# Row products of a recommendation tower: chunk pairs on the two halves of the PE array, in two PSUM banks

### Which function is being tuned?

```python
y = layer_norm(jnp.einsum('bnd,ed->bne', sparse_t, Ws), gs, bs)
y = jnp.einsum('bne,pn->bep', y, Wsi)
y = layer_norm(y, gsi, bsi)
y = jnp.swapaxes(y, 1, 2)
T = jnp.concatenate([x[:, None, :], y], axis=1)
Z = jnp.einsum('bnd,bmd->bnm', T, T)
...
h = jnp.maximum(h @ W_top1 + b_top1, 0.0)
h = jnp.maximum(h @ W_top2 + b_top2, 0.0)
y = h @ W_top3
```

### What was edited?

The two chunks of a pair are multiplied each on its own 64 partitions, with a weight of 64 rows, and their results go to two PSUM banks (even chunks to bank 0, odd ones to bank 1). Each bank holds both quarters in flight, two slots each. The products of a quarter now wait for the scaling of the quarter just before (`ya_done` at `n`), where they waited for that of the quarter before it. The squares are two instructions, one for each bank. On ACT the scaling of a quarter stands ahead of the squares of the next quarter. `rowsT` is no longer zeroed at the start, and only one weight is centred.

```diff
+        ws = col("ws", 0, P)
+        def of_chunk(k, i):
+            return p_ya[i % 2][:, 2 * (k % 2) + i // 2, :]
...
             def project_rows(t, k, n):
...
-                if real(n - 2):
-                    pe.wait_ge(ya_done, n - 1)
+                if real(n - 1):
+                    pe.wait_ge(ya_done, n)
                 for i, c in enumerate(CHUNKS[k % QPB]):
-                    last = pe.matmul(p_ya[k % 2][:, i, :], rowsT[:, k % 2, i // 2, :], ws[i % 2],
+                    half = slice(D * (i % 2), D * (i % 2 + 1))
+                    last = pe.matmul(of_chunk(k, i), rowsT[half, k % 2, i // 2, :], ws[half, :],
                                      start=True, stop=True)
...
             def square_rows(t, k, n):
-                act.activation(sqa[:, k % 2, 0:m, :], p_ya[k % 2][:, 0:m, :], ACT.Square).then_inc(sqa_done, 1)
+                for b in range(2):
+                    r = 2 * (k % 2)
+                    last = act.activation(sqa[:, k % 2, b:m:2, :], p_ya[b][:, r:r + (m + 1 - b) // 2, :], ACT.Square)
+                last.then_inc(sqa_done, 1)
...
             def normalise_rows(t, k, n):
-                    last = act.activation(ya[:, k % 4, i, :], p_ya[k % 2][:, i, :], ACT.Copy,
+                    last = act.activation(ya[:, k % 4, i, :], of_chunk(k, i), ACT.Copy,
...
             def iteration(t):
                     if has(n - LAG_AN):
                         deviation_rows(t, k - LAG_AN, n - LAG_AN)
+                        normalise_rows(t, k - LAG_AN, n - LAG_AN)
                     if has(n - LAG_G) and (k - LAG_G) % 2:
                         evacuate_gram(t, k - LAG_G, n - LAG_G)
                     if has(n - LAG_A):
                         square_rows(t, k - LAG_A, n - LAG_A)
                     if has(n):
                         evacuate_rows(t, k, n)
-                    if has(n - LAG_AN):
-                        normalise_rows(t, k - LAG_AN, n - LAG_AN)
...
-            dve.memset(rowsT[:, :, :, :], 0.0).then_inc(zeroed, 1)
+            dve.memset(xs[:, :], 0.0).then_inc(zeroed, 1)
...
-            centre(col("ws", 0, 2 * P).rearrange("p (g e) -> p g e", g=2), 2, P).then_inc(ws_done, 1)
+            centre(col("ws", 0, P).rearrange("p (g e) -> p g e", g=1), 1, P).then_inc(ws_done, 1)
```

More of the change, by code:

```diff
@@ L108 @@
                   ("mi", NK * NEXT), ("mj", NK * NEXT), ("bs", P), ("ident", P), ("mask", NCOL),
-                  ("wsi", CPB * PR), ("ws", 2 * P)]:
+                  ("wsi", CPB * PR), ("ws", P)]:
     COLS[_name] = (NPAR, _n)
@@ L283, in dlrm @@
         ident = col("ident", 0, P)
-        ws = [col("ws", P * g, P) for g in range(2)]
+        ws = col("ws", 0, P)
+        def of_chunk(k, i):
+            return p_ya[i % 2][:, 2 * (k % 2) + i // 2, :]
         def pack(g):
@@ L929, in layout @@
             mask[:, BDCOL[c] + s - a] = sample == s
-    wsT = np.zeros((P, 2, P), f)
     wst = np.asarray(x["L0_rec_Ws"]).T
-    wsT[:D, 0], wsT[D:, 1] = wst, wst
+    wsT = np.concatenate([wst, wst], axis=0)
     wsiT = np.asarray(x["L0_rec_Wsi"]).T
@@ L960, in layout @@
         "ident": np.eye(P, dtype=f), "mask": mask,
-        "wsi": wsiT[field].transpose(1, 0, 2).reshape(P, CPB * PR), "ws": wsT.reshape(P, 2 * P),
+        "wsi": wsiT[field].transpose(1, 0, 2).reshape(P, CPB * PR), "ws": wsT,
     }
```

### Where does the old version spend its time?

The page is one execution under the profiler, slowest core; times in us unless marked ns, Lnnn a source line. Parts: engine busy times, 40 slices in busy tenths (PEclk is TensorE's granted clock), DMA queues, the critical chain, the costliest instruction groups (busy, mean ns, idle before and its releaser), DMA issues.

```text
span 180.6 us, 5317 instructions
## 1 busy us (share of the span) xinstructions
PE 155.0 (86%) x1986; PEld 132.4 (73%) x1986; DVE 131.0 (73%) x340; ACT 115.9 (64%) x376; POOL 103.0 (57%) x108
## 2 busy tenths in 40 slices
PE   0876889995999798989999988999999789973984
PEld 0336787684448667879999977999999689971972
DVE  2871559986316989997778999966889997676062
ACT  3020466895519999897876879888777786532131
POOL 2787777777777777777777777777774000000000
PEclk9995699999699999999999999999999999999999
DMA  5764534111111111111111111111111000000000
GB/s 188 276 183 148 148 87 140 33 24 32 24 29 25 29 25 29 27 29 27 29 25 32 24 33 27 24 22 29 27 24 22 0 0 4 5 0 0 4 0 0
DMA packets 5365, 8.29 MB, mean 46 GB/s; under 512 B 1889, under 2 KB 2017, under 8 KB 5346
## 3 DMA queue, kind: packets, MB, share of 16 engines
q0 software_dynamic: 3328, 3.41, 10.3%
q1 hardware_dynamic: 2018, 4.62, 7.9%
HBM read 8.02 MB, written 0.00 MB: 44 GB/s over the span
## 4 chain that ended last, share of the span: by engine, by line
PE 38%; POOL 16%; DVE 15%; issue 14%; ACT 12%; DMA 3%; DVEq 0%; ACTq 0%
POOL rows L352 16%; PE p_m L447 10%; PE p_yb L397 9%; PE p_ya L378 6%; DVE yb L725 3%; PE p_m L528 2%; PE p_z L408 2%; ACT ya L596 2%; PE p_m L420 2%; PE p_m L464 2%; ACT sqa L576 2%; PE p_tr L368 1%; DVE va L711 1%; DMA rows<-in_table,idx 1%; DVE zr L755 1%
## 5 line engine op out<-in xcount | busy, mean ns | idle before, releaser
L352 POOL DMA_INDIRECT rows<-in_table,idx x104 | 102.8, 988 | 34.3 <-issue 29.6
L397 PE MATMUL p_yb<-bd,ya 128*128 128x192 f32 (+4 forms) x256 | 41.3, 305 | 0.0
L397 PEld LDWEIGHTS p_yb<-bd,ya 128*128 128x128 f32 x256 | 38.6, 193 | 0.1
L378 PE MATMUL p_ya<-par,rowsT 128*128 128x128 f32 x208 | 32.0, 293 | 6.9 <-ACT ya L596 6.1
L378 PEld LDWEIGHTS p_ya<-par,rowsT 128*128 128x128 f32 x208 | 26.4, 195 | 9.5 <-issue 5.0
L596 ACT ACTIVATE ya<-p_ya,ra 128x128 f32<-128x128 f32 x104 | 30.1, 371 | 1.1 <-DVE ra L718 0.9
L725 DVE SCALAR_TENSOR_TENSOR yb<-p_yb,par,bw 128x512 f32<-128x512 f32 x32 | 23.9, 746 | 5.3 <-PE p_yb L397 5.1
L711 DVE TENSOR_REDUCE va<-sqa 128x3 f32<-128x384 f32 (+1 forms) x32 | 18.5, 579 | 9.7 <-ACT sqa L576 9.7
L582 ACT ACTIVATE sqb<-yb 128x512 f32<-128x512 f32 x32 | 20.2, 632 | 4.2 <-DVE yb L725 4.2
L744 DVE TENSOR_TENSOR tt<-yb,rb 128x512 f32<-128x512 f32 x32 | 22.2, 692 | 0.8
L732 DVE TENSOR_REDUCE vb<-sqb 128x16 f32<-128x512 f32 x32 | 21.0, 658 | 0.0
(11 more groups left out here) (97 smaller groups left out, 181.0 us busy)
## 6 DMA issues: line engine op xcount, KB each, us to landing
rows<-in_table,idx POOLq DMA_INDIRECT x104, 2.5
w1s<-in_w SPq DMA_DIRECT2D x5, 256.0 KB, 4.0
wl<-in_wlin SPq DMA_DIRECT2D x5, 256.0 KB
par<-in_params SPq DMA_DIRECT2D x1, 691.0 KB, 3.9
dense_sb<-in_dense SPq DMA_DIRECT2D x1, 640.0 KB, 5.1
w2s<-in_w SPq DMA_DIRECT2D x1, 512.0 KB, 3.6
ids_sb<-in_ids SPq DMA_DIRECT2D x1, 104.0 KB, 2.1
out_y<-ys SPq DMA_DIRECT2D x1, 2.0 KB
```

The costliest lines, as they stand in the source:

```text
L352: pool.indirect_dma_start(rows[:, j, :], None, table, bass.IndirectOffsetOnAxis(ap=idx[:, CPT * t + j:CPT * t + j + 1], axis=0),).then_inc ...
L378: last = pe.matmul(p_ya[k % 2][:, i, :], rowsT[:, k % 2, i // 2, :], ws[i % 2], start=True, stop=True)
L397: last = pe.matmul(p_yb[k % 2][:, a - lo:b - lo, :], ya[:, kk % 4, i, :], bd[:, r:r + (b - a) * PR], start=(c == parts[0]), stop=(c == par ...
```

### How long did it take before?

| | |
|---|---|
| median of three runs | 182.78 us (180.22 to 184.46) |
| the profiled execution: its time, its span | 182.38 us, 180.6 us |
| mean granted clock of PE | 0.972 |
| PE busy | 155.0 us (86%) |
| DVE busy | 131.0 us (73%) |
| ACT busy | 115.9 us (64%) |
| POOL (gathers) busy | 103.0 us (57%) |

### Faster or slower?

New time over old: 1.575, so slower.

The changed kernel takes 285.62 us (median of four runs, 283.98 to 287.94) against 183.23 us (180.22 to 184.46) for the kernel before: ratio 1.575, 95% interval 1.545 to 1.604. It is far slower, and far slower than forecast. Some runs of a kernel show a lower granted clock and take over 1.5% longer than its fastest run; the ratios leave them out, and where they move a median the text gives the other runs too.

The account below looks back on a forecast made before the run. The pipeline of quarters, 4.32 us each, was taken as the bound; the stricter wait closes a 5.44 us loop, 1.12 more over 30 quarters: 182.8 + 34 - 2 = 215, stated as 214 us, 8 in 10 between 200 and 226.

Parts of the forecast that it names:

- a loop must close within each quarter: Products, squares, row sums, VectorE's other in-order work to the reciprocal, scaling and next products: 5.44 us a quarter, 1.12 more.
- 0.6 us if the halves overlap: Row products on PE: 0.94 us a quarter before, estimated at 0.6 if the two halves overlap.
- the loop was summed at PE's full clock: Loop terms were VectorE's work, scaling, products, squares and hand-overs, 5.44 us a quarter, with no term for the granted clock.
- the forecast, 214: Whole kernel: 182.8 + 34 - 2 = 215, stated as 214 us; slower by over 2% at chance 0.89.
- 5.44 us for the loop: Loop through each quarter: VectorE's 3.63 us plus 1.81, which is 1.12 us more a quarter, 34 us over 30 quarters.
- VectorE's busy time: VectorE's work in the loop: 15.80 and 17.77 us busy in two 20 us stretches, 3.63 us a quarter.
- 1.81: Loop time added to VectorE's work: scaling, products, squares and hand-overs, 2.47 us, less 0.66 of field sums run while waiting.
- what could go further: Back-end pieces on VectorE wait for PE inside the loop, which could make the slowdown larger; no size given.
- 2 us given back in the tail: Emptier tail and smaller preparation give back about 2 us of the whole time.
- scaling early on ACT helps: Placing the scaling early on ACT helps the loop, but VectorE reaches the reciprocal only at its next iteration's head; no size.

Follow-up runs that it names:

- PE kept busy: The whole change plus three extra 128x256 products with unread results at the end of each quarter of PE's loop, against the changed kernel: 250.07 us.
- the shorter loop: The whole change, but with root, reciprocal and scaling right after the same quarter's squares and sums, ahead of field work: 201.89 us, ratio 1.099 to the kernel before.
- the wait alone: The kernel before with only the stricter wait and scaling ahead of the squares on ACT; 128-row products, one bank a quarter, one square instruction: 280.02 us, ratio 1.531.

### Why was the prediction right in its direction and wrong in its size?

**The main cause** is the closed loop that the change makes through every quarter. The kernel before, given only the stricter wait and the order on ACT that the wait needs, took 280.0 us, ratio 1.531 (1.515 to 1.547), while the whole change took 285.6 us. Of those 97.6 us over 182.4 us, the order on ACT alone makes 17.1 (199.55 us), and the wait on top of it 80.5. With wait, halves and banks kept, but the field and back-end work taken out of the loop, the kernel took 201.9 us. Of the way round this loop that ends last more than half is PE's: row products, transposes, field products and back-end products, one after another, then VectorE's and ScalarE's work on them, the reciprocal, the scaling, and the next row products.

**Right: a loop must close within each quarter. Wrong: its path.** The prediction said that products, squares, sums, VectorE's other in-order work, reciprocal and scaling would have to close within one quarter. A loop does: PE's wait for the scaling ahead of the products grew from 6.1 to 71.2 us, and the pace went from 4.32 to 7.47 us a quarter. But the prediction gave PE only the row products in it. VectorE's wait for the field products, 5.1 us before, became 37.5 us, in 30 quarters of 32; and in the chain of work that ended last, from 20 to 244 us, row squares and sums hold 0.3 us and PE's pieces over half. In one turn of 9.77 us row products, transposes, field products and back-end products took 6.81 us of PE, one after another.

**Right: the products.** They were put at 0.6 us if the halves overlap. At full clock four chunks hold PE for 0.64 us (products at 137.65, transposes at 138.29, with PE kept busy), as long as three chunks do (130.95 to 131.59); in the kernel before, four took 1.00 (products at 99.45, transposes at 100.45) and three 0.77 (95.54 and 96.31). The halves do overlap. What this gains is small beside the wait for the scaling. The split squares went from 16.9 to 18.5 us of ACT in all.

The rows that follow these products, two of the kernel with PE kept busy (with its products), then two of the kernel before:

```profile
130.95 0.71 PE L383 MATMUL p_ya<-par,rowsT 64*128 64x128 f32 x6
131.59 0.44 PE L372 MATMUL p_tr<-par,rows 128*128 128x128 f32 x2
...
96.31 0.38 PE L368 MATMUL p_tr<-par,rows 128*128 128x128 f32 x2
...
100.45 0.38 PE L368 MATMUL p_tr<-par,rows 128*128 128x128 f32 x2
```

**Wrong, the largest step: the loop was summed at PE's full clock.** The prediction had no term for the clock; it put this at nothing. PE waited 71.2 / 32 = 2.2 us a quarter; after such a wait, of 2.79 us, it came back at 0.50 of the clock, and not only the products (1.23 us for four chunks, 0.72 at full clock) but the transposes and field products, which VectorE then waits for inside the loop, stretched: 2.34 us against 1.26. With three idle-time products a quarter added on PE, the clock went from 0.77 to 0.965 and the time from 285.6 to 250.1 us (247.8 in the two runs at that clock). So at least about 36 of the 71.6 us between the forecast, 214, and the measured 285.6 hang on the clock; the share may be larger, as the added work isn't free.

**Wrong, the second step: 5.44 us for the loop even at full clock.** With the clock held it was 6.41 us, which the added products lengthen somewhat: they hold 8.8 us of the chain that ended last, over some 30 quarters. VectorE's busy time, 3.63 us in the prediction, was about right (some 3.6: 112.16 us busy in 200, at 6.41 us a quarter). Its wait ahead of the row sums was 2.10 us and not 1.81. And the prediction counted VectorE's other work at its busy time, as if it never waited: it waits for PE's field products (0.39 us a quarter, 1.17 at the lower clock: 37.5 us over 32 quarters) and in the back end, since PE does all that behind the products that open the loop, and ACT puts the field squares ahead of the row root. The prediction named such waits as what could go further, but gave them no price. The sum of terms came out below the mean loop of each kernel with this wait and the long loop, 6.41 us at the least; it was used as the likeliest case.

**Wrong, without weight for the end: 2 us given back in the tail.** The stretch after the last products grew by 3.3 us, and the first products started 0.7 us later.

**Wrong, and unseen: the order on ACT.** The prediction said that scaling early on ACT helps. With the old wait kept, that order alone costs 17.1 us (199.55 us against 182.43), because the next squares now stand behind a scaling that waits for VectorE's reciprocal; DVE's wait for the squares grew from 9.7 to 35.8 us in that kernel. It was in the predicted loop only as a part of the stricter wait.

### What carries over to other kernels?

When a change tightens a wait from two steps back to one, count the whole path round the loop through every in-order engine on it, the one that opens the loop too, with the work of other stages between and ahead of its parts, and with the waits which that work has itself on the engine that opens the loop; the sum of busy times is only a lower bound. If this leaves PE idle for microseconds in each turn, sum its pieces in the loop once at the low clock too. A stage moved earlier on its engine delays what stands behind it, if its input comes late.

### What did the runs show of the hardware?

- More work on PE made the kernel faster: three products of 128x256 a quarter whose results nobody reads, 48.3 us of PE time in all, took 35.6 us off (37.8 in the two runs at a clock of 0.965), with the granted clock at 0.965 instead of 0.77. With them PE's gap at the same place in the loop was 1.50 us and the clock was 1.00 before and after it; without them, after a gap of 2.79 us, it was at 0.50. After a gap of 2.46 us in the kernel with the added products it was at 0.50 too.
- The mean clock over the span was 0.972 in the kernel before, 0.948 with the order on ACT alone, 0.93 with the shorter loop, 0.823 with the wait alone and 0.77 in the whole change.
- Products of two chunks on the two halves of the array ran at the same time in fp32: 0.64 us for three chunks as for four at full clock, where products over all 128 rows took 0.77 and 1.00 us.
